# A fused four-layer kernel: the third cross attention turned by halves with its transposed tiles moved to the scalar engine, and the last layer's hidden tile quantised in two parts with its block maxima taken early

## The chip, the cores and the metric

The kernel runs on one core of one Trainium2 chip. The metric is the device time of one execution in microseconds (us), the median over the runs. Engines are named as in the profile: PE is the tensor engine (PEld its weight loads), DVE the vector engine, ACT the scalar engine, POOL GpSimd, SP the engine that issues the DMAs.

## The reference

The reference is a stack of four layers on x (8 batches of 128 rows by 512 columns, f32). Each layer is a layer norm, a cross attention on the context `ctx_4096`, a gated residual add, a layer norm, a feed-forward part and another gated add. Only two of these eight parts matter here:

```python
# third cross attention: k = v = context, q = layer norm of x, each 8 batches of c = 128 by n = 512
scores = jnp.einsum('bcn,bcm->bnm', k, q) / jnp.sqrt(jnp.float32(input_dim))
attn = jax.nn.softmax(scores, axis=-1)
out = jnp.einsum('bnm,bcm->bcn', attn, v)

# last feed-forward part (layer 3): I = 1376 hidden columns, blocks of 16, the last 128 columns quantised twice
g = jnp.maximum(jnp.max(jnp.abs(h)) / (448.0 * 6.0), 1e-08)          # one maximum over the whole hidden tensor
s = jnp.maximum(jnp.max(jnp.abs(vb), axis=-1, keepdims=True) / 448.0, 1e-08)   # per block of 16
q = (vb / s).astype(jnp.float8_e4m3fn).astype(jnp.float32) * s
q1 = _fp8_block_qdq(outl); q2 = _fp8_block_qdq(outl - q1)            # the last 128 columns
y = Am @ Wd.T * gm
```

## The kernel before

All engines run one program each, a list of nine stages (four cross attentions, four feed-forward parts, one preparation of weights), and a barrier of all engines stands between two stages. Inside a stage the order on every engine is written out by hand; the engines meet on semaphores. Most loops go over the 8 batches, in pairs of two (`pairs`), so that the double buffers have fixed addresses. SBUF is one slab; `view(offset, n)` cuts tiles out of it.

**Third cross attention** (`sp_x2`, `pe_x2`, `act_x2`, `dve_x2`, lines 1343 to 1456). Per batch, SP loads the context tile and its transpose into one of two buffers each (L1359, L1360), the load for batch b waiting until the product of batch b-2 is done (L1366). PE makes four score tiles of 128 by 512 (L1383, each in its own bank), DVE takes the negated row maximum (`mx`, L1429), ACT the exponential with its row sum (L1409), DVE the reciprocal of the sum and the scaling (`en`, L1433 and L1435). PE turns the four tiles with 16 transposes (L1391) through banks 2 and 3, DVE copies each turned tile out (`et`, L1439), and PE multiplies them with the transposed context (`product`, L1374, 4 products). DVE adds the result to X (L1419) and takes the moments for the next norm (L173). PE's order is: scores of b, product of b-1, the four turns of b. DVE's is: norm of b+1, the maxima and scalings of b, add of b-1, the four copies of b. A stage end waits for the last add.

**Last feed-forward part** (`dve_f3`, `act_f3`, `pe_f3`, lines 1595 to 1852). In its first half PE computes gate and up for three column chunks per batch (L1803), ACT the silu (L1751), DVE the product of both into the hidden tile H (L1689) and, per batch, the largest magnitude of a row of H (L1692, one number per row). DVE also normalises and quantises the input (`middle`, `low`, `quant`). A chunk of PE may start once DVE is through with the chunk two before it (L1800). When all 8 batches are there, the maximum of all rows and partitions is taken (L1708, and POOL at L1504), and `dve_scale` works the global scale out. In its second half, for each batch, DVE quantises H (`quant8`, L1624 to L1661, called at L1714): block maxima of 1376 columns (L1639), scales and their reciprocals (L1642 to L1649), multiply (L1651), rounding to fp8 in four instructions (`round8`, L1615 to L1621), multiply back (L1655), and the same again on the last 128 columns (from L1635). A drain stands behind nearly every instruction. PE turns the 11 blocks of columns (`turn_h`, L1827) into banks 0 to 2, ACT copies them out (L1766, L1768), PE multiplies with the down weights (`down`, L1834, 11 products of 512 columns, the last with 96 rows), and DVE adds (L1719). PE's order is: down of b, then turn of b+1. SP stores the result of each batch.

An f32 matmul stands as two MATMUL records in the trace, so four products of 512 columns are eight of them.

Of the kernel before, what the change touches and what calls it, by code (L numbers as in the profile page):

```python
# [22 lines left out]
ds = bass.ds  # L23
# [59 lines left out]
def build(nc, t, out):  # L83
    ctx = ExitStack()
    with ctx:
# [1258 lines left out]
        x2_c = [view(take(D), D) for _ in range(2)]  # L1344
        x2_cT = [view(take(D), D) for _ in range(2)]
# [9 lines left out]
        s2_T, s2_ET, s2_Y = sem("x2_T"), sem("x2_ET"), sem("x2_Y")  # L1355

        def sp_x2(sp):
            def load(b, u):
                sp.dma_start(x2_c[u], t["ctx"][ds(b, 1)].rearrange("a p n -> p (a n)")).then_inc(s2_c[u], 16)  # L1359
                sp.dma_start(x2_cT[u].rearrange("p (k n) -> p k n", k=KC), t["ctxT"][:, :, ds(b * P, P)])\  # L1360
                  .then_inc(s2_c[u], 16)
            load(0, 0)
            load(1, 1)

            def later(b, u):
                sp.wait_ge(s2_Y, b - 1)  # L1366
                load(b, u)
            pairs(sp, 2, B, later)

        def pe_x2(pe):  # L1370
            def product(b, u):
                pe.wait_ge(s2_ET, b * KC + KC)
                for m in range(KC):
                    mm = pe.matmul(bank[:, 4 + u, :], x2_cT[u][:, m * P:(m + 1) * P], x2_ET[u][:, m, :],  # L1374
                                   start=(m == 0), stop=(m == KC - 1))
                mm.then_inc(s2_Y, 1)

            def batch(b, u, first=False):
                pe.wait_ge(s2_xn, b + 1)
                pe.wait_ge(s2_c[u], b * 16 + (32 - 16 * u))  # L1380

                def scores(q):
                    pe.matmul(x2_S[q], x2_c[u][:, q * P:(q + 1) * P], x2_xn[u],  # L1383
                              start=True, stop=True).then_inc(s2_S, 1)

                def turn(q):
# [13 lines left out]
            batch(0, 0, True)  # L1400
            pairs(pe, 1, B - 1, batch)
            batch(B - 1, 1)
            product(B - 1, 1)

        def act_x2(act):
            def batch(b, u):
                for q in range(KC):
                    act.wait_ge(s2_mx, b * KC + (q + 1))
                    act.activation(x2_E[q], x2_S[q], ACT.Exp, bias=x2_nm[q], accum_out=x2_sm[q])  # L1409
                    act.drain().then_inc(s2_E, 1)  # L1410
            pairs(act, 0, B, batch)

        def dve_x2(dve):
            dve_stats(dve, float(P) ** -0.5)
            norm(dve, x2_xn[0], 0, rstd2).then_inc(s2_xn, 1)

            def add(b, u):
                dve.wait_ge(s2_Y, b + 1)
                dve.scalar_tensor_tensor(out=Xb(b), in0=bank[:, 4 + u, :], scalar=tg(2), in1=Xb(b),  # L1419
                                         op0=ALU.mult, op1=ALU.add)  # L1420
                dve_moments(dve, b)

            def batch(b, u, first=False, last=False):
                if not last:
                    norm(dve, x2_xn[1 - u], b + 1, rstd2).then_inc(s2_xn, 1)

                def mx(q):
                    dve.wait_ge(s2_S, b * KC + (q + 1))
                    dve.tensor_reduce(x2_nm[q], x2_S[q], AX.X, ALU.max, negate=True).then_inc(s2_mx, 1)  # L1429

                def en(q):
                    dve.wait_ge(s2_E, b * KC + (q + 1))
                    dve.reciprocal(x2_rc[q], x2_sm[q])  # L1433
                    dve.drain()
                    dve.tensor_scalar(x2_E[q], x2_E[q], x2_rc[q], None, ALU.mult).then_inc(s2_EN, 1)  # L1435

                def et(q):
                    dve.wait_ge(s2_T, b * KC + (q + 1))
                    dve.tensor_copy(x2_ET[u][:, :, q * P:(q + 1) * P],  # L1439
                                    bank[:, 2 + q % 2, :].rearrange("p (m n) -> p m n", m=KC)).then_inc(s2_ET, 1)  # L1440
                mx(0)
                mx(1)
                en(0)
                mx(2)
                en(1)
                mx(3)
                en(2)
                en(3)
                if not first:
                    add(b - 1, 1 - u)  # L1450
                for q in range(KC):
                    et(q)
            batch(0, 0, first=True)
            pairs(dve, 1, B - 1, batch)
            batch(B - 1, 1, last=True)
# [152 lines left out]
        s3_Q, s3_QT, s3_QTo, s3_Y, s3_X = sem("f3_Q"), sem("f3_QT"), sem("f3_QT_out"), sem("f3_Y"), sem("f3_X")  # L1608
        CH = [(0, 512), (512, 512), (1024, I3 - 1024)]
# [376 lines left out]
```

## Time and profile before

| what | value |
|---|---|
| median of 3 runs | 2192.56 us (2185.75 to 2193.37) |
| the profiled execution's own time | 2191.6 us |
| its span in the profile | 2189.8 us |
| mean granted clock of PE in it | 0.927 |
| PE busy | 1845.2 us, 84% |
| DVE busy | 1288.0 us, 59% |
| ACT busy | 573.8 us |
| the third cross attention | about 877 to 981 us |
| the last feed-forward part | about 1846 us to the end; its second half from about 2036 us |

The profile's page gives busy time per engine, then the chain of work that ended last: from the last instruction back, at each step to what released it. That chain is what a change has to shorten. Queries of the trace give the same for a stretch, the instructions in order of time, and groups of equal instructions with their mean duration.

### The profile page before, as it was taken

To read this page: it belongs to the slowest core of one execution; us is meant where nothing else is said; L and a number is where in the kernel's file an instruction comes from. 1 tells how busy PE (TensorE), PEld (TensorE's weight loads), DVE (VectorE), ACT (ScalarE), POOL (GpSimd) and SP (SyncE) were. 2 spreads that over 40 slices of the span, in tenths; PEclk is the share of its full clock that TensorE was granted. 3 is DMA by queue.
4 is the path that set the end of the run, shared out by engine and by line. 5 is a ranking of instruction groups with operands and counts; after the bars stand their busy time and mean duration, and the time that the engine had idled before them with its cause. 6 is when DMAs were issued, how large, how long until landed. Compare 5 with 4: busy or idle time off the path is not lost.

```text
span 2189.8 us, 24333 instructions
## 1 busy us (share of the span) xinstructions
PE 1845.2 (84%) x7976; PEld 1251.0 (57%) x7976; DVE 1288.0 (59%) x2170; ACT 573.8 (26%) x1774; POOL 379.2 (17%) x300
## 2 busy tenths in 40 slices
PE   5999676999999998778789999899898954999577
PEld 2555353666767675335567677677676734555233
DVE  5899765363636374774563553644636565554785
ACT  1555363131313121222131231322313212111000
POOL 1444231210101000001421303213112132000000
PEclk9899786999999999899799999999999977999788
DMA  4000200001010101120011111111111032000000
GB/s 184 0 0 0 73 2 0 22 1 36 0 36 0 59 13 39 48 82 1 13 45 58 45 38 35 54 53 40 42 61 45 10 93 65 0 0 0 5 15 19
DMA packets 26113, 73.07 MB, mean 33 GB/s; under 512 B 3400, under 2 KB 8840, under 8 KB 22872
## 3 DMA queue, kind: packets, MB, share of 16 engines
q1 hardware_dynamic: 21432, 58.49, 7.8%
q0 software_dynamic: 4640, 14.09, 2.3%
q8 instruction: 19, 0.31, 0.1%
q14 instruction: 22, 0.18, 0.0%
HBM read 64.84 MB, written 7.73 MB: 33 GB/s over the span
## 4 chain that ended last, share of the span: by engine, by line
PE 59%; DVE 20%; issue 6%; DVEq 5%; ACT 3%; ACTq 3%; DMA 2%; POOL 2%; SPq 0%; POOLq 0%
PE bank L71 29%; PE bank L1803 7%; PE bank L893 4%; PE bank L836 4%; PE bank L1189 3%; DVE slab L1084 2%; PE bank L871 2%; DVE small L424 2%; ACTq L956 2%; PE bank L1383 2%; DVE small L1076 1%; PE bank L1374 1%; DVEq L431 1%; PE bank L1834 1%; DVE slab L1107 1%
## 5 line engine op out<-in xcount | busy, mean ns | idle before, releaser
L71 PE MATMUL bank<-x_part,x_part 128*128 128x512 f32 (+2 forms) x2176 | 619.6, 405 | 10.2 <-DVE X L1125 10.1
L71 PEld LDWEIGHTS bank<-x_part,x_part 128*128 128x128 f32 (+2 forms) x2176 | 401.7, 188 | 121.5 <-DVE X L1125 22.7
L986 POOL TENSOR_TENSOR x_part<-slab,x_part 128x2048 fp32r<-128x2048 f32 (+5 forms) x50 | 158.2, 3182 | 407.3 <-ACTq L923 406.5
L953 ACT ACTIVATE slab<-bank,small 128x128 f32<-128x128 f32 (+1 forms) x384 | 149.3, 401 | 187.3 <-DVE small L1076 186.1
L71 PE MATMUL bank<-x_part_-4096_65,x_part 128*128 128x512 f32 x512 | 165.7, 402 | 9.1 <-DVE slab L1055 7.4
L893 PE MATMUL bank<-slab 128*96 128x512 f32 (+1 forms) x256 | 129.7, 608 | 48.1 <-DVE slab L1107 48.1
L1803 PE MATMUL bank<-slab 128*128 128x512 f32 (+1 forms) x384 | 151.0, 550 | 0.7 <-ACT slab L1742 0.7
L836 PEld LDWEIGHTS bank<-slab 96*128 96x128 f32 (+1 forms) x1024 | 127.6, 193 | 25.4 <-issue 24.2
L1076 DVE TENSOR_REDUCE small<-bank 128x4 f32<-128x512 f32 (+1 forms) x96 | 83.1, 866 | 96.6 <-PE bank L836 96.5
L836 PE MATMUL bank<-slab 96*128 96x128 f32 (+1 forms) x1024 | 130.9, 276 | 0.0
L71 PE MATMUL bank<-x_part_-4096_49,x_part 128*96 128x512 f32 x384 | 124.6, 399 | 1.7 <-DVE x_part L1031 1.7
L1055 DVE TENSOR_SCALAR slab<-bank,cols 128x512 f32<-128x512 f32 x64 | 48.0, 751 | 130.6 <-PE bank L71 130.2
L1125 DVE SCALAR_TENSOR_TENSOR X<-bank,tcol,X 128x512 f32<-128x512 f32 x96 | 71.8, 748 | 86.7 <-PE bank L71 86.7
L71 PEld LDWEIGHTS bank<-x_part_-4096_65,x_part 128*128 128x128 f32 x512 | 98.1, 192 | 34.2 <-DVE slab L1055 7.9
L1803 PEld LDWEIGHTS bank<-slab 128*128 128x128 f32 x384 | 72.8, 191 | 72.4 <-issue 58.9
L373 ACT ACTIVATE slab<-bank,small 128x128 f32<-128x128 f32 x256 | 90.4, 365 | 89.8 <-DVE small L424 89.8
L943 ACT ACTIVATE slab<-bank 96x512 f32<-96x512 f32 (+1 forms) x32 | 19.0, 595 | 347.7 <-PE bank L71 347.1
L1084 DVE TENSOR_TENSOR slab<-slab,small 128x512 f32<-128x512 f32 (+1 forms) x96 | 103.8, 1081 | 7.2
L696 POOL TENSOR_TENSOR slab<-slab,small 128x512 f32<-128x512 f32 (+1 forms) x24 | 25.5, 1062 | 447.0 <-DVE slab L692 447.0
L871 PE MATMUL bank<-eye,slab 128*128 128x128 f32 x512 | 74.8, 280 | 30.7 <-DVE slab L1084 30.6
L1834 PE MATMUL bank<-slab 128*128 128x512 f32 (+1 forms) x176 | 88.9, 666 | 12.1 <-ACTq L1769 12.1
L922 ACT ACTIVATE x_part<-slab 128x2048 fp32r<-128x2048 f32 (+5 forms) x50 | 62.9, 1306 | 119.0 <-DMA slab<-in_wo 108.8
(240 smaller groups left out, 2798.8 us busy)
## 6 DMA issues: line engine op xcount, KB each, us to landing
slab<-in_wq SPq DMA_DIRECT2D x8, 1024.0 KB, 4.8
slab<-in_wo SPq DMA_DIRECT2D x8, 1024.0 KB, 4.8
slab<-in_ctx SPq DMA_DIRECT2D x16, 256.0 KB, 2.7
slab<-in_ctxT SPq DMA_DIRECT2D x2, 2048.0 KB, 7.6
quantised_gate_up<-slab SPq DMA_DIRECT2D x16, 256.0 KB
slab<-in_wq SPq DMA_DIRECT2D x4, 768.0 KB, 4.3
slab<-in_wo SPq DMA_DIRECT2D x4, 768.0 KB, 5.6
X<-in_x SPq DMA_DIRECT2D x2, 1024.0 KB, 6.7
```

What stands on the lines that cost most here:

```text
L71: mm = pe.matmul(to, l, r, start=first and i == 0, stop=last and i == 2)
L373: act.activation(x0_E[r][:, h * P:(h + 1) * P], bank[:, r, h * P:(h + 1) * P], ACT.Exp, bias=nm0[r][:, h:h + 1], accum_out=sm0[r][:, h:h + 1])
L836: mm = pe.matmul(bank[:, 2 * (b % 2) + at // 512, at % 512:at % 512 + P], qT[0:HD, h, b * P:(b + 1) * P], kT[0:HD, s, b * P:(b + 1) * P], ...
L871: mm = pe.transpose(T[:, s, h * P:(h + 1) * P], Eb[b % 2][:, h * nk + s * P:h * nk + (s + 1) * P], eye[:, :])
L893: mm = pe.matmul(O_[0:HD, :], v[:, s, b, :], ET[b % 2][:, s * 512:(s + 1) * 512], start=(s == 0), stop=(s == nsrc - 1))
L953: act.activation(Eb[b % 2][:, at:at + nk], bank[:, 2 * (b % 2) + at // 512, at % 512:at % 512 + nk], ACT.Exp, bias=nm[b % 2][:, h:h + 1], ...
L986: pool.tensor_tensor(low_[0:n], w[0:n], high[0:n].bitcast(F32), ALU.subtract)
L1076: dve.tensor_reduce(nm[b % 2], flat(S[b % 2]).rearrange("p (h n) -> p h n", h=G), AX.X, ALU.max, negate=True).then_inc(s_mx, 1)
L1084: dve.tensor_tensor(e3, e3, rc[b % 2].unsqueeze(2).to_broadcast([P, G, nk]), ALU.mult).then_inc(s_EN, 1)
L1125: dve.scalar_tensor_tensor(out=X[:, b * D:(b + 1) * D], in0=Y_, scalar=tg(L), in1=X[:, b * D:(b + 1) * D], op0=ALU.mult, op1=ALU.add).then ...
L1803: mm = pe.matmul(bank[:, 4 + 2 * r + s_, 0:w], f3_AT[u][:, k * P:(k + 1) * P], w_[:, k, at:at + w], start=(k == 0), stop=(k == KC - 1))
L1834: mm = pe.matmul(bank[:, 6 + u, :], f3_HT[u][0:h, i * P:(i + 1) * P], wdT[0:h, i, :], start=(i == 0), stop=(i == IT - 1))
```

## The change

Third cross attention:
- The context is loaded once for all 8 batches into one tile by two DMAs of four batches each, issued right behind the load of its transpose `cT`, one barrier earlier, and nothing in the stage's loop is loaded. The transposed context is read out of `cT`, which was already being loaded there.
- The four copies of turned tiles (`et` on DVE) become four copies on ACT (`turned`), mixed with the exponentials of the next batch.
- PE's order becomes: turns 0 and 1 of batch b, scores 0 of b+1, turn 2, scores 1, turn 3, scores 2, scores 3, product of b. The product also waits for the add of b-2. PE's loop over batches 1 to 6 is written out.
- DVE's norm is made two batches ahead instead of one, between `en(2)` and `en(3)`; the add of b-1 stands behind `en(3)`.

Last feed-forward part:
- In the first half, the row maximum over 1376 columns (L1692) becomes 86 block maxima per batch, with their floor and reciprocal, kept for all 8 batches in `h_scale` and `h_inv` (688 columns each). The block maxima, scales and reciprocals of 1376 columns are gone from the second half.
- The rounding of four DVE instructions becomes one magnitude on ACT (`ACT.Abs`, scaled by 2^20) and two `scalar_tensor_tensor` on DVE. The last 128 columns are done likewise.
- DVE hands a batch to PE in two steps: the first nine column blocks are there once the main part is done (`first_part`), the last two when the second quantisation is (`second_part`). `divide` of batch b+2 stands between.
- The turned tiles of batch b go to banks 0 to 2 or 3 to 5 by turns ("banks of their own"), and the turn of batch b+1 stands inside the product of batch b, before its last two column blocks.
- The add of b-2 stands behind `second_part(b)`, instead of the add of b behind the quantisation of b+1.

The diff, cut to what the prediction speaks of:

```diff
+        x2_c = view(27000, B * D)
...
         def sp_x2(sp):
-            def load(b, u):
-                sp.dma_start(x2_c[u], t["ctx"][ds(b, 1)].rearrange("a p n -> p (a n)")).then_inc(s2_c[u], 16)
...
-            pairs(sp, 2, B, later)
+            for half in range(2):
+                sp.dma_start(x2_c.rearrange("p (b n) -> p b n", b=B)[:, half * 4:half * 4 + 4, :],
+                             t["ctx"].rearrange("b p n -> p b n")[:, half * 4:half * 4 + 4, :]).then_inc(s2_c[half], 16)
...
         def pe_x2(pe):
...
+                turn(0)
+                turn(1)
                 for q in range(KC):
-                    scores(q)
-                if not first:
-                    product(b - 1, 1 - u)
-                for q in range(KC):
-                    turn(q)
+                    if not last:
+                        scores(q)
+                    if q < 2:
+                        turn(q + 2)
+                pe.wait_ge(s2_ET, b * KC + KC)
+                if not first:
+                    pe.wait_ge(s2_X, b + (n2_X - 1))
+                for m in range(KC):
+                    mm = pe.matmul(bank[:, 4 + u, :], cT[:, m, ds(b * P, P)], x2_ET[u][:, m, :],
+                                   start=(m == 0), stop=(m == KC - 1))
...
+            for b in range(2, B - 1):
+                batch(b, b % 2)
...
         def act_x2(act):
...
+            def batch(b, u):
+                turned(b, u, 0)
+                turned(b, u, 1)
+                exp(b + 1, 0)
+                turned(b, u, 2)
+                exp(b + 1, 1)
+                turned(b, u, 3)
+                exp(b + 1, 2)
+                exp(b + 1, 3)
...
         def dve_x2(dve):
...
-                for q in range(KC):
-                    et(q)
```

```diff
                 dve.drain()
-                dve.tensor_reduce(f3_am[:, ds(b, 1)], H[:, ds(b * I3, I3)], AX.X, ALU.max, apply_absolute_value=True)
+                dve.tensor_reduce(largest, blocks(H[:, ds(b * I3, I3)]), AX.X, ALU.max, apply_absolute_value=True)
+                dve.drain()
+                dve.tensor_scalar(inverse, largest, 1e-30, None, ALU.max)
+                dve.drain()
+                dve.reciprocal(inverse, inverse)
...
-            dve.tensor_reduce(f3_mx, f3_am, AX.X, ALU.max).then_inc(s3_am, 1)
+            dve.tensor_reduce(f3_mx, h_scale, AX.X, ALU.max).then_inc(s3_am, 1)
             dve_scale(dve, f3_gm, f3_rgm, 2)
+            dve.tensor_scalar(f3_cap, f3_rgm, 1e8, None, ALU.mult)
...
+            dve.tensor_scalar(h_inv, h_inv, 448.0, f3_cap, ALU.mult, ALU.min)
...
+            def divide(b, u):
+                dve.tensor_tensor(blocks(h_U[u]), blocks(H[:, ds(b * I3, I3)]), each(h_inv[:, ds(b * NB3, NB3)], P, NB3),
+                                  ALU.mult).then_inc(s3_U, 1)
+            def rounded(v, M):
+                dve.scalar_tensor_tensor(out=v, in0=M, scalar=1.5 * 2.0 ** 14, in1=v, op0=ALU.max, op1=ALU.add)
+                dve.drain()
+                dve.scalar_tensor_tensor(out=M, in0=M, scalar=1.5 * 2.0 ** 14, in1=v, op0=ALU.max, op1=ALU.subtract)
+                dve.drain()
+            def first_part(b, u, first):
+                dve.wait_ge(s3_M, b + (n_M + 1))
+                rounded(h_U[u], h_M[u])
+                if not first:
+                    dve.wait_ge(s3_QT, b - 1)
+                dve.tensor_tensor(blocks(h_A[u]), blocks(h_M[u]), each(h_scale[:, ds(b * NB3, NB3)], P, NB3),
+                                  ALU.mult).then_inc(s3_Q, 1)
+                dve.drain()
+            def outlier(b, u):
+                dve.scalar_tensor_tensor(out=h_O[u], in0=H[:, ds(b * I3 + (I3 - SEL), SEL)], scalar=f3_rgm,
+                                         in1=h_A[u][:, I3 - SEL:I3], op0=ALU.mult, op1=ALU.subtract)
+                dve.drain()
+                dve.tensor_reduce(h_os[u], blocks(h_O[u]), AX.X, ALU.max, apply_absolute_value=True)
+                dve.drain()
+                dve.tensor_scalar(h_os[u], h_os[u], 1.0 / 448.0, 1e-8, ALU.mult, ALU.max)
+                dve.drain()
+                dve.reciprocal(h_oi, h_os[u])
+                dve.drain()
+                dve.tensor_tensor(blocks(h_O[u]), blocks(h_O[u]), each(h_oi, P, SEL // BLK), ALU.mult).then_inc(s3_O, 1)
+            def second_part(b, u):
+                dve.wait_ge(s3_OM, b + (n_OM + 1))
+                rounded(h_O[u], h_OM[u])
+                dve.tensor_tensor(blocks(h_OM[u]), blocks(h_OM[u]), each(h_os[u], P, SEL // BLK), ALU.mult)
+                dve.drain()
+                A = h_A[u][:, I3 - SEL:I3]
+                dve.tensor_tensor(A, A, h_OM[u], ALU.subtract).then_inc(s3_Q, 1)
+            def last(b, u, first=False, more=True):
+                first_part(b, u, first)
+                outlier(b, u)
+                if more:
+                    divide(b + 2, u)
+                second_part(b, u)
+                if not first:
+                    add(b - 2, u)
...
         def act_f3(act):
...
+            def magnitude(b, u):
+                act.wait_ge(s3_U, b + (n_U + 1))
+                act.activation(h_M[u], h_U[u], ACT.Abs, scale=2.0 ** 20).then_inc(s3_M, 1)
...
-            pairs(act, 0, B, QT_out)
+            def hidden(b, u, more=True):
+                outlier_magnitude(b, u)
+                if more:
+                    magnitude(b + 2, u)
+                QT_out(b, u)
...
         def pe_f3(pe):
             def turn_h(b, u):
-                pe.wait_ge(s3_Q, b + 1)
+                pe.wait_ge(s3_Q, b * 2 + 1)
                 for i in range(IT):
+                    if i == (I3 - SEL) // P:
+                        pe.wait_ge(s3_Q, b * 2 + 2)
...
             def down(b, u, first=False, more=True):
                 pe.wait_ge(s3_QTo, b + 1)
+                if not first:
+                    pe.wait_ge(s3_X, b - 1)
                 for i in range(IT):
+                    if i == IT - 2 and more:
+                        turn_h(b + 1, 1 - u)
...
             sp.dma_start(cT, t["ctxT"]).then_inc(s_cT, 16)
+            sp_x2(sp)
             sp.wait_ge(s_bar, 4 * 4)
-            sp_x2(sp)
             sp_x3(sp)
```

## Rows read from the trace of the kernel before

**Rows 1.** The profile's page: the chain that ended last, shares by engine.

```profile
PE 59%; DVE 20%; issue 6%; DVEq 5%; ACT 3%; ACTq 3%; DMA 2%; POOL 2%; SPq 0%; POOLq 0%
```

**Rows 2.** Stretches: length, busy PE, PEld, DVE, ACT, POOL; clock, DMA share, GB/s.

```profile
877.00:981.00 104.00, 80.95 (x256) 40.46 (x256) 76.93 (x171) 24.89 (x64) 1.64 (x1) 0.92 0.23 68
...
2036.00:2190.00 154.00, 104.92 (x264) 50.57 (x264) 118.91 (x189) 11.18 (x16) 0.36 (x1) 0.80 0.04 14
```

**Rows 3.** The chain, third cross attention: start, us, what.

```profile
895.45 3.45 PE bank L1374 x8
...
902.82 5.33 PE bank L1383 x8
...
912.30 3.37 DMA slab<-in_ctxT
...
915.72 3.70 PE bank L1383 x8
...
923.57 3.08 DMA slab<-in_ctxT
...
974.99 3.71 PE bank L1374 x8
```

**Rows 4.** Waits of SP: us in total, times, longest.

```profile
SPq L1359 <- PE bank L1374: 72.3, 6, 18.9
```

**Rows 5.** Groups by line and shape: busy us, mean ns, idle before; last row from the chain.

```profile
L1439 DVE COPY slab<-bank 128x512 f32<-128x512 f32 x18 | 11.5, 682 | 1.1 <-PE bank L1391 1.1
L1217 ACT ACTIVATE slab<-bank 128x512 f32<-128x512 f32 x16 | 9.6, 597 | 30.3 <-PE bank L1167 30.2
L1409 ACT ACTIVATE slab<-bank,small 128x512 f32<-128x512 f32 x16 | 11.0, 688 | 35.2 <-DVE small L1429 35.2
...
1945.27 0.44 PE bank L1776 x4
```

**Rows 6.** In order of time, first half of the last part, DVE and PE.

```profile
1963.35 0.75 DVE L1689 SCALAR_TENSOR_TENSOR slab<-bank,small,slab 128x512 f32 x1 [0.31 <-issue]
...
1966.73 4.90 PE L1803 MATMUL bank<-slab 128*128 128x352 f32 x16
```

**Rows 7.** Groups by line and shape, second half of the last part.

```profile
L1655 DVE TENSOR_TENSOR slab<-slab,small 128x1376 f32<-128x1376 f32 x8 | 12.7, 1593 | 0.6
L1617 DVE TENSOR_SCALAR slab<-slab 128x1376 f32<-128x1376 f32 x8 | 7.0, 877 | 0.6
L1646 DVE RECIPROCAL small<-small 128x86 f32<-128x86 f32 x8 | 5.5, 691 | 0.6
L1766 ACT ACTIVATE slab<-bank 128x1280 f32<-128x1280 f32 x8 | 9.9, 1237 | 128.8 <-PE bank L1827 128.8
```

**Rows 8.** In order of time, second half of the last part: its start.

```profile
2036.39 0.16 DVE L1708 TENSOR_REDUCE small<-small 128x1 f32<-128x8 f32 x1
...
2037.83 1.59 DVE L1639 TENSOR_REDUCE small<-slab 128x86 f32<-128x1376 f32 x1
...
2049.79 0.35 DVE L1635 SCALAR_TENSOR_TENSOR slab<-slab,small 128x128 f32<-128x128 f32 x1
...
2051.47 0.23 DVE L1615 TENSOR_SCALAR slab<-slab 128x128 int32<-128x128 int32 x1
...
2053.62 2.58 PE L1827 MATMUL bank<-eye,slab 128*128 128x128 f32 x11 [20.19 <-DVE slab L1660]
...
2057.70 12.45 PE L1834 MATMUL bank<-slab 128*128 128x512 f32 x22 [1.51 <-ACTq L1769]
```

**Rows 9.** In order of time, the same half: the second product and the last.

```profile
2072.87 9.71 PE L1834 MATMUL bank<-slab 128*128 128x512 f32 x22 [1.51 <-ACTq L1769]
...
2174.08 12.29 PE L1834 MATMUL bank<-slab 128*128 128x512 f32 x22 [1.51 <-ACTq L1769]
```

**Rows 10.** Waits in the same half: us in total, times, longest.

```profile
PE bank L1827 <- DVE slab L1660: 36.0, 7, 20.2
```

**Rows 11.** Groups of ACT: the table loads inside the last part.

```profile
L1751 ACT ACT_TABLE_LOAD x3 | 3.8, 1283 | 0.1
```

More of the change, by code:

```diff
@@ new lines, in pe_x2, with exp, turned @@
+            batch(0, 0, first=True)
+            batch(1, 1, first=True)
+            for b in range(2, B - 1):
+                batch(b, b % 2)
+            batch(B - 1, 1, last=True)
+        def act_x2(act):
+            def exp(b, q):
+                act.wait_ge(s2_mx, b * KC + (q + 1))
+                act.activation(x2_E[q], x2_S[q], ACT.Exp, bias=x2_nm[q], accum_out=x2_sm[q])
+                act.drain().then_inc(s2_E, 1)
+            def turned(b, u, q):
+                act.wait_ge(s2_T, b * KC + (q + 1))
+                act.activation(x2_ET[u][:, :, q * P:(q + 1) * P],
+                               bank[:, 2 + q % 2, :].rearrange("p (m n) -> p m n", m=KC), ACT.Copy).then_inc(s2_ET, 1)
+            def batch(b, u):
+                turned(b, u, 0)
[6 more added lines that the diff above has]
+                exp(b + 1, 3)
+            for q in range(KC):
+                exp(0, q)
+            batch(0, 0)
+            pairs(act, 1, B - 1, batch)
+            for q in range(KC):
+                turned(B - 1, 1, q)
@@ L1419, in add @@
                 dve.scalar_tensor_tensor(out=Xb(b), in0=bank[:, 4 + u, :], scalar=tg(2), in1=Xb(b),
-                                         op0=ALU.mult, op1=ALU.add)
+                                         op0=ALU.mult, op1=ALU.add).then_inc(s2_X, 1)
                 dve_moments(dve, b)
[L1423 to L1448, printed above, removed]
-                if not first:
-                    add(b - 1, 1 - u)
-                for q in range(KC):
-                    et(q)
@@ L1453, in dve_x2, with mx, en @@
-            batch(0, 0, first=True)
-            pairs(dve, 1, B - 1, batch)
-            batch(B - 1, 1, last=True)
+            def mx(b, q):
+                dve.wait_ge(s2_S, b * KC + (q + 1))
+                dve.tensor_reduce(x2_nm[q], x2_S[q], AX.X, ALU.max, negate=True).then_inc(s2_mx, 1)
+            def en(b, q):
+                dve.wait_ge(s2_E, b * KC + (q + 1))
+                dve.reciprocal(x2_rc[q], x2_sm[q])
+                dve.drain()
+                dve.tensor_scalar(x2_E[q], x2_E[q], x2_rc[q], None, ALU.mult).then_inc(s2_EN, 1)
@@ new lines, in batch @@
+            def batch(b, u, add_behind=True, norm_ahead=True):
+                mx(b, 0)
+                mx(b, 1)
+                en(b, 0)
+                mx(b, 2)
+                en(b, 1)
+                mx(b, 3)
+                en(b, 2)
+                if norm_ahead:
+                    norm(dve, x2_xn[u], b + 2, rstd2).then_inc(s2_xn, 1)
+                en(b, 3)
+                if add_behind:
+                    add(b - 1, 1 - u)
+            batch(0, 0, add_behind=False)
+            pairs(dve, 1, B - 3, batch)
@@ L1720, in add @@
                                          op0=ALU.mult, op1=ALU.add).then_inc(s3_X, 1)
-            quant_h(0, 0)
-            def last(b, u):
-                quant_h(b + 1, 1 - u)
-                add(b, u)
-            last(0, 0)
-            pairs(dve, 1, B - 1, last)
+            divide(0, 0)
+            dve.tensor_scalar(h_scale, h_scale, f3_rgm, -1.0 / 448.0, ALU.mult, ALU.mult)
+            dve.drain()
+            dve.tensor_scalar(h_scale, h_scale, -1e-8, None, ALU.min)
+            dve.drain()
+            def last(b, u, first=False, more=True):
[6 more added lines that the diff above has]
+                    add(b - 2, u)
+            first_part(0, 0, True)
+            outlier(0, 0)
+            divide(1, 1)
+            second_part(0, 0)
+            divide(2, 0)
+            last(1, 1, True)
+            pairs(dve, 2, B - 2, last)
+            last(B - 2, 0, more=False)
+            last(B - 1, 1, more=False)
+            add(B - 2, 0)
             add(B - 1, 1)
@@ L1838, in pe_f3 @@
             turn_h(0, 0)
-            def both(b, u):
-                down(b, u)
-                turn_h(b + 1, 1 - u)
-            both(0, 0)
-            pairs(pe, 1, B - 1, both)
-            down(B - 1, 1)
+            down(0, 0, True)
+            down(1, 1, True)
+            pairs(pe, 2, B - 2, down)
+            down(B - 2, 0)
+            down(B - 1, 1, more=False)
         def sp_f3(sp):
```

77 lines of the change are left out of this document (44 added, 33 removed).

## The prediction

> **What bounds the kernel now.** I read the chain of waits first, since only what lies on it can shorten the run. PE carries 59% of it and DVE 20% [rows 1]. Two stretches matter for this change, and they have different limits.
>
> In the third cross attention the chain goes through PE and a DMA by turns: products, then a DMA of the transposed context, then the scores of the next batch [rows 3]. The load of a batch is issued when the product of two batches before is done, so SP waits on PE six times, 72.3 us in all [rows 4]. Scores follow each other from 902.82 to 915.72, 12.9 us, and to the landing at 926.65 (923.57 + 3.08), 10.9 us: 12 us a batch. The long period has its eight score records in 5.33 us, the short one in 3.70 [rows 3]: PE stood idle before it and its clock fell, the granted clock of the stretch is 0.92 [rows 2]. Engines are not full: per batch DVE is busy 76.93 / 8 = 9.6 us, ACT 24.89 / 8 = 3.1 us [rows 2].
>
> In the second half of the last part DVE bounds: PE waited for its last instruction 36.0 us [rows 10], DVE is busy 118.91 of 154 us at a PE clock of 0.80 [rows 2]. Its quantisation of one batch takes from 2037.83 to 2053.6 [rows 8], 15.7 us, and with the add the period is (2174.08 - 2057.70) / 7 = 16.6 us [rows 8, 9].
>
> **Part 1, the third cross attention.** Loads: they go from the loop to a barrier earlier. Two DMAs, issued while PE works through the feed-forward part; the DMA row shows 3.37 us for a 256 KB tile, the 2 MB tile has over 50 us until it is wanted. Cost zero; if it landed late, PE would start late once, by a few us. SP passes the next stage's weight loads earlier too, into memory that this stage doesn't touch.
>
> PE per batch at full clock: the product 3.45 us (895.45), four score tiles the same eight records, 3.45, and 4 turns of four transposes each, 0.44 [rows 5], 1.76. Sum 8.66 us. The order puts one wait in: the product wants all four turned tiles from ACT. From the start of a batch, PE has score 0 done at 2 x 0.44 + 0.86 = 1.74; DVE's maximum takes 0.69 (no longer than its copy, 0.68 [rows 5]), so 2.5; exponential 0.69 [rows 5] with its sum and drain 0.9, so 3.4; the copy of turn 2 0.6 [rows 5], 4.0; the second exponential 0.9, 4.9; the copy of turn 3 0.6, 5.6. PE itself would be ready at 1.76 + 3.45 = 5.2. So the product starts at 5.6 and ends at 9.1; with hand-overs between engines I take 9.3. DVE loses four copies, 2.7 us, and is at 6.9; ACT gains 4 x 0.6 and is at 5.5. Neither bounds; the norm two batches ahead and the add behind have slack of over 2 us. The last batch has no scores: turns and copies 3.2 us, product 3.45, 6.65.
> The first product ends at 898.90 as before (895.45 + 3.45); then 6 x 9.3 + 6.65 gives 961.35, where the last product now ends at 978.70 (974.99 + 3.71) [rows 3]. **Gain 17.3 us.** Bounds: at 8.66 a batch 21, at the best period of now (10.9) 7.7. The written-out loop on PE has no row of its own; the stage before it is written out too and runs without gaps, zero to 2 us.
>
> **Part 2, first half of the last part.** The reduce over 1376 columns costs the same with 86 results (1.59 us [rows 8]) as with one. Added per batch: the floor, about 0.2, the reciprocal 0.69 [rows 7], two drains, register work: 1.1 to 1.3 us. DVE then does the next norm and quantisation later, and the first chunk's product (1963.35 to 1964.10) with it. PE wants that before its chunk at 1966.73 [rows 6]: 2.6 us of slack against 1.3. Cost zero in the loop, and at most 8 x 1.3 = 10 us were the slack not there. After the last batch it is exposed: 1.1 us, and the maximum over 688 columns instead of 8 takes about 0.8 (half of 1.59) instead of 0.16. Together 1.8 us.
>
> **Part 3, second half.** Fill: the first quantising instruction stood at 2037.83, now 2039.6. Then a small product 0.2, `h_inv` over 688 columns 0.5 (0.877 for 1376 [rows 7]), at 2040.4 `divide` 1.59, 2042.0; the magnitude on ACT 1.24 x 1376/1280 = 1.33 and hand-overs, 2043.5 (two scalings of 688 lie beside it). Now `scalar_tensor_tensor` on 1376 columns in SBUF: no row. Its lower end is a tensor_tensor, 1.59 [rows 7]; the 128-wide one takes 0.35 [rows 8]; the upper end is 2.0, the 0.75 for 512 columns from PSUM [rows 6] in proportion. I take 1.65, as both share the per-column rate of the tensor_tensor row. Each drain adds 0.08. So rounding 3.46, multiply back 1.67 (2048.6), the outlier's five steps 1.68 (2049.79 to 2051.47 [rows 8]), `divide` of the next 1.55, second part four small steps 1.5: 2053.4, where it is 2053.6 today [rows 8]. Nothing is won in the fill.
> PE has nine blocks turned by then; two turns and the copy out (1.5 us from last turn to product [rows 8]) start the first product at 2055.5.
> Steady DVE batch: 3.46 + 1.67 + 1.68 + 1.55 + 1.5 + add 0.75 and register work = 10.7 us, against 16.6. Steady PE batch: 22 records at 0.43 = 9.43 (9.71 in the row with its tail [rows 9]) and 11 turns at 0.11 = 1.2 [rows 5], 10.65. The copy out wants 1.5 us [rows 8] behind the last turn, and four records, 1.72 us, stand there now: hidden. ACT has 0.3 + 1.33 + 1.5 = 3.2 us a batch; the magnitude of b+2 is done before the last turns of b. I take 10.8.
> So: first product 12.45 as now (cold) and 1.2 of turns, to 2069.2; six of 10.8, to 2134.0; the last 9.43, 2143.4. It now ends at 2186.37 (2174.08 + 12.29 [rows 9]). **Gain 43.0 us.** Bounds: 10.65 a batch gives 44; 11.5 (at 2.0 for each rounding step) 38.8.
>
> **Sum.** 17.3 + 43.0 = 60.3 us. The profiled execution's 2191.6 (span 2189.8 and 1.8 around it) becomes 2131.3; the median of the runs is 1.0 above that execution, so 2132.
>
> **A table on ACT.** `ACT.Abs` stands nowhere in the trace. Table loads of 1.28 us do, inside a loop of the last part [rows 11], where Silu and Copy change. If Abs and Copy made ACT load at each change, the copy out would take 2.8 instead of 1.5, 1.1 more than its cover, 7 x 1.1 = 8 us: 2140. If it loads once, nothing. The Trainium skill, ScalarE: Activation LUTs, section on table sets, says that copy, identity and abs are in every set; by that rule none is loaded for them. No row here shows it for Abs.
>
> **The rivals.**
> (a) *The clock stays where it is.* Products in the last part now take 12.45 or 12.29 us as often as 9.71 [rows 8, 9], since PE idles up to 4 us before them. For it: DVE at 10.7 and PE at 10.65 are so close that PE will wait a little each batch. Against: a wait of some tenths, against some us now, and the first half of this part runs without a fall. If products kept 12.4, the period is 13.7, 7 x 2.9 = 20 us given back: 2152.
> (b) *The clock falls and stays down: slower.* Each product at half clock is 22 x 0.86 = 18.9 us, the turns 2.58 as in the cold row [rows 8], 21.5 a batch: the last product ends at 2055.5 + 7 x 21.5 + 18.9 = 2224.9, 38.5 later than now, less 17.3, so 2214. It decides from a period of 18.7 on. For it only that six banks are turned through with small waits in each batch; against it the same density in the first half. The Trainium skill, TensorE: Matmul & The Clock Gate, section on psum-queue depth-cycling, speaks for it: it tells of a kernel that cycled through PSUM banks with micro-idles between groups and whose clock went up and down. By that rule the time is between (a) and (b). The trace doesn't agree so far, as rows 3 show the fall only behind waits of DMA or DVE.
> (c) *ACT doesn't keep up in the cross attention.* The exponential's wait behind a turned copy and DVE's maximum make a ring; at 10.9 a batch the gain there is 7.7: 2142.
> (d) *The change doesn't do what it says:* if `second_part` waits for the copy out on ACT (both in one queue), the turn of b+1 comes after the product instead of amid it: 1.7 us more a batch, 12 us: 2144.
>
> **Chances.** Forecast 0.70; table loads 0.07; (a) 0.08; (c) 0.06; (d) 0.05; (b) 0.03; 0.01 for no gain at all by something else. The range from 2122 to 2152 takes in both better ends (4 + 1 us, and 4 us of spread as the runs before show) and all cases but (b). About 0.5% (11 us) is what a measurement of this kernel can tell from no change; only (b) and the nameless case miss it: faster 0.95, same 0.02, slower 0.03.
>
> **What would show it.** No DMA in the chain between 880 and 960, scores about 9.3 us apart, granted clock there near 1. L1692's successor with 86 results at 1.59, no new wait of PE on the product of H. In the second half, products all near 9.4 us, 10.8 apart, PE's wait on DVE under 1 us a batch, the rounding at 1.65. Wrong: a period above 12 in either loop, products at 12 us, table loads between Abs and Copy, or a first product of the down weights later than 2055.5 - 17.3 = 2038.2.

## The result, and the profile after

The changed kernel takes 2125.1 us (median of 4 runs, 2124.2 to 2126.3), beside 2191.95 us of the kernel before (4 runs): a ratio of 0.971, interval 0.969 to 0.973. The forecast was 2132 with a range of 2122 to 2152. The profiled execution took 2125.33 us, its span is 2123.5.

The page's chain by engine, beside [rows 1]:

```profile
PE 63%; DVE 17%; issue 6%; DVEq 4%; ACT 3%; ACTq 3%; POOL 2%; DMA 1%; POOLq 1%; SPq 0%
```

PE's share rose from 59 to 63% and DVE's fell from 20 to 17%: the second half of the last part turned from DVE to PE, and the attention from a DMA to a path through DVE and ACT, as the rows below show. The stretches of [rows 2] at their new places (length, then busy PE, PEld, DVE, ACT, POOL; clock, DMA share, GB/s):

```profile
878.00:962.00 84.00, 74.10 (x256) 37.28 (x256) 55.92 (x133) 41.63 (x96) 1.64 (x1) 0.96 0.09 35
...
2030.00:2122.00 92.00, 87.22 (x255) 41.79 (x255) 65.52 (x103) 22.80 (x30) 0.00 (x0) 0.96 0.05 20
```

In the cross attention DVE went from 77 busy us to 56 and ACT from 25 to 42; PE's records are as many and shorter, since its clock rose from 0.92 to 0.96. Two batches of it in the chain (start, us, what), which answer to [rows 3]:

```profile
920.55 0.82 ACTq L1409
...
921.62 0.61 ACT slab L1413
...
922.27 3.70 PE bank L1391 x8
925.97 0.87 PE bank L1377 x8
926.84 0.87 PE bank L1369 x2
927.74 0.70 DVE small L1445
928.47 0.69 ACT slab L1408
...
931.36 3.70 PE bank L1391 x8
```

No DMA is left. From product to product (L1391) it is 9.09 or 9.23 us by turns, 9.16 in the mean, and the chain leaves PE after score 0 (L1369): maximum (L1445), exponential (L1408), a copy, the second exponential, the copy of turn 3 (L1413), product. That is the ring that the prediction worked out, with ACT in it.

The chain of the second half of the last part, beside [rows 8, 9]:

```profile
2032.13 1.24 ACT slab L1860
...
2033.61 9.60 PE bank L1948 x18
2043.21 1.20 PE bank L1937 x11
2044.41 9.50 PE bank L1948 x22
2053.91 1.20 PE bank L1937 x11
2055.11 9.58 PE bank L1948 x22
```

Nothing but PE from the first product on: products (L1948) with their turns (L1937) are 10.70 to 10.78 us apart, where DVE had set 16.6. Groups of the same half by shape (busy us, mean ns, idle before):

```profile
L1754 DVE SCALAR_TENSOR_TENSOR slab<-slab 128x1376 f32<-128x1376 f32 x8 | 12.7, 1593 | 0.6
...
L1752 DVE SCALAR_TENSOR_TENSOR slab<-slab 128x1376 f32<-128x1376 f32 x8 | 12.7, 1585 | 0.3 <-ACT slab L1852 0.3
...
L1852 ACT ACTIVATE slab<-slab 128x1376 f32<-128x1376 f32 x8 | 10.8, 1350 | 15.4 <-DVE slab L1747 15.3
...
L1738 DVE TENSOR_REDUCE small<-slab 128x1 f32<-128x688 f32 x1 | 0.9, 870 | 0.1
```

The rounding step that no row showed takes 1.59 us, no more than a tensor_tensor. The magnitude takes 1.35, and no table load stands in this half. DVE starts the same instruction 10.4 us apart (10.3 at the next batch):

```profile
2062.85 1.58 DVE L1752 SCALAR_TENSOR_TENSOR slab<-slab 128x1376 f32<-128x1376 f32 x1
...
2073.25 1.58 DVE L1752 SCALAR_TENSOR_TENSOR slab<-slab 128x1376 f32<-128x1376 f32 x1
```

so it has some 0.4 us a batch in hand beside PE's 10.77. The first half of the part did not grow:

```profile
1964.22 0.75 DVE L1713 SCALAR_TENSOR_TENSOR slab<-bank,small,slab 128x512 f32 x1 [0.31 <-issue]
...
1966.53 4.90 PE L1911 MATMUL bank<-slab 128*128 128x352 f32 x16
```

The chunk's product ends at 1964.97, 1.56 us before PE's chunk begins, against 2.63 us in [rows 6]: the block maxima took 1.07 us of the slack and nothing of the time.

### The profile page after: what moved, and what is told of

It reads as the page before. It is cut to its first block, busy times and chain, and to the rows that moved or that the text cites. A ratio compares the mean times of both kernels' runs of the same rounds, so it can differ in the third digit from the quotient of the medians.

```text
span 2123.5 us, 24133 instructions
## 1 busy us (share of the span) xinstructions
PE 1821.0 (86%) x7976; PEld 1239.4 (58%) x7976; DVE 1233.4 (58%) x2086; ACT 604.7 (28%) x1822; POOL 379.1 (18%) x300
## 4 chain that ended last, share of the span: by engine, by line
PE 63%; DVE 17%; issue 6%; DVEq 4%; ACT 3%; ACTq 3%; POOL 2%; DMA 1%; POOLq 1%; SPq 0%
PE bank L71 30%; PE bank L1911 7%; PE bank L893 4%; PE bank L1948 4%; PE bank L836 4%; PE bank L1189 3%; DVE slab L1084 2%; PE bank L871 2%; DVE small L424 2%; ACTq L956 2%; DVE small L1076 1%; PE bank L1391 1%; DVEq L431 1%; DVE slab L1107 1%; DVE slab L437 1%
## 5 line engine op out<-in xcount | busy, mean ns | idle before, releaser
L71 PEld LDWEIGHTS bank<-x_part,x_part 128*128 128x128 f32 (+2 forms) x2176 | 401.7, 188 | 121.9 <-DVE X L1125 22.7
L1911 PE MATMUL bank<-slab 128*128 128x512 f32 (+1 forms) x384 | 150.1, 548 | 0.7 <-ACT slab L1828 0.7
L373 ACT ACTIVATE slab<-bank,small 128x128 f32<-128x128 f32 x256 | 90.7, 366 | 89.8 <-DVE small L424 89.8
L893 PEld LDWEIGHTS bank<-slab 128*96 128x96 f32 (+1 forms) x256 | 41.2, 176 | 84.0 <-issue 42.1
## 6 DMA issues: line engine op xcount, KB each, us to landing
slab<-in_mask SPq DMA_DIRECT2D x1, 2048.0 KB, 10.6
```

The source lines that it names most:

```text
L71: mm = pe.matmul(to, l, r, start=first and i == 0, stop=last and i == 2)
L373: act.activation(x0_E[r][:, h * P:(h + 1) * P], bank[:, r, h * P:(h + 1) * P], ACT.Exp, bias=nm0[r][:, h:h + 1], accum_out=sm0[r][:, h:h + 1])
L893: mm = pe.matmul(O_[0:HD, :], v[:, s, b, :], ET[b % 2][:, s * 512:(s + 1) * 512], start=(s == 0), stop=(s == nsrc - 1))
L1911: mm = pe.matmul(bank[:, 4 + 2 * r + s_, 0:w], f3_AT[u][:, k * P:(k + 1) * P], w_[:, k, at:at + w], start=(k == 0), stop=(k == KC - 1))
```

## The experiments

Two stretches are compared in all runs. "Attention" is from the variance instruction (L182) ahead of the stage to the one behind it: 102.7 us before, 83.2 after. "Second half" is from the start of the last gate and up record to the end of the span: 156.8 before, 111.9 after. Each run has the kernel before measured beside it on the same chip. Runs e1 to e4 shared one chip, e5 to e8 a second, e9 to e12 a third.

**e1 and e2, each part alone.** The edits are the hunks of the change for the one part (with the move of `sp_x2`), or for the other.

> The third cross attention as in the change, the last part as before. Theory (the two parts add): the stretch from the moments' end before it to its last product takes 81.6 us as in the changed kernel, against 101.2, so 19.5 us less than before in the profile, about 2172. Rival (part of the gain in the attention comes back later, since the next stages start earlier and collide with something): less than 16 us less.

> The last part as in the change, the attention as before. Theory: from the last chunk of H to the last add 107.7 us as in the changed kernel against 152.5, so 44.9 us less than before, and with the first half of the part untouched about 2147. Rival (the loads of the attention or its shorter stage had a share in the 2 us that the changed kernel won between the two parts): 47 us less, about 2145.

e1: 2166.1 us beside 2186.7, ratio 0.990 (0.988 to 0.992), 20.6 us; attention 83.4 us. e2: 2148.5 us, ratio 0.982 (0.979 to 0.984), 38.3 us; second half 112.9. The product of both ratios is 0.972, inside the interval of the whole change: the parts add within the noise. In us they sum to 58.9, against 63.3 of the whole change in e11 and 66.9 in the first comparison; the executions of e2 alone lie 9 us apart (2144.4 to 2153.8), so a small effect of one part on the other is not excluded.

e2 took about the 2147 us that were expected, but beside its own kernel before it won 38.3 us and not 45. e1 shows one reason: its second half, whose code is the one of before, took 152.9 us, and so did e3's and e4's (152.7), not 156.8. The profile on which the sum was built had that half some 4 us longer than three other executions of the same code. The 4 us are the clock at its very end. DVE sets the pace up to the last batch, and then PE's last turn and product stand bare. In e1 they took, in order of time:

```profile
2152.98 1.42 PE L1842 MATMUL bank<-eye,slab 128*128 128x128 f32 x11 [1.54 <-DVE slab L1675]
2155.91 9.71 PE L1849 MATMUL bank<-slab 128*128 128x512 f32 x22 [1.51 <-ACTq L1784]
```

In the trace of before the same two took 2.61 and 12.29 us (the last row of [rows 9]), 3.8 us more. In turn the unchanged attention took 106.1 us in e2 and 103.9 in e9, where it was 102.7.

**e3, the context loaded ahead.** The loads move as in the change, PE's loop over the batches is written out as there, and nothing else changes.

```diff
-                pe.wait_ge(s2_c[u], b * 16 + (32 - 16 * u))
...
-                    pe.matmul(x2_S[q], x2_c[u][:, q * P:(q + 1) * P], x2_xn[u],
+                    pe.matmul(x2_S[q], x2_c[:, ds(b * D + q * P, P)], x2_xn[u],
...
-                    mm = pe.matmul(bank[:, 4 + u, :], x2_cT[u][:, m * P:(m + 1) * P], x2_ET[u][:, m, :],
+                    mm = pe.matmul(bank[:, 4 + u, :], cT[:, m, ds(b * P, P)], x2_ET[u][:, m, :],
```

> The kernel before, with the context loaded once ahead and read from there, and nothing else. Theory: the DMA leaves the chain, and the period becomes that of the engines in the old order, about 10.8 us a batch instead of 12.0: 8 to 10 us less than before. Rival (the DMA wait was the whole loss): about 9.2 us a batch, 19 us less.

2181.2 us, ratio 0.997 (0.995 to 0.999), 5.5 us and so less than the 8 to 10 expected; attention 94.3 us, 8.4 less than in the trace of before, and 11.8 less than the same code in e2 on this chip. Its chain shows what was late next:

```profile
935.99 0.75 DVE X L1413
...
937.60 0.60 DVE slab L1433
...
938.33 1.22 PE bank L1381 x8
939.56 3.44 PE bank L1373 x8
```

PE's turns 2 and 3 (L1381) wait for DVE's copies of turns 0 and 1 (L1433), which stand behind the add and the moments. Scores are 10.6 us apart (928.97 to 939.56). So the load in the loop was about half of the loss: 8.4 of 19.5 us by the trace of before, 11.8 of 22.7 by e2. The rival, that it was all of it, is out.

PE's own rows of the kernel before, in order of time, show what that half was made of:

```profile
901.38 1.23 PE L1391 MATMUL bank<-eye,slab 128*128 128x128 f32 x8 [1.62 <-DVE slab L1439]
902.82 5.33 PE L1383 MATMUL bank<-slab 128*128 128x512 f32 x8 [0.21 <-DMA slab<-in_ctxT]
...
914.08 1.23 PE L1391 MATMUL bank<-eye,slab 128*128 128x128 f32 x8 [1.62 <-DVE slab L1439]
915.72 3.70 PE L1383 MATMUL bank<-slab 128*128 128x512 f32 x8 [0.42 <-DMA slab<-in_ctxT]
```

In each batch of the loop PE already stood for DVE's copy (1.62 us), and the DMA kept it only 0 to 0.4 us more (up to 1.15 in e2). The chain, which names what came last, put the whole load in its place. The larger share is the clock: the scores took 5.33 us in every other batch, and in e3, with the same 1.62 us of idle time, 3.60 in every batch of the loop, at a granted clock of 1.00 from 900 to 935 us. Why the clock fell in one batch and not in the next, these idle times don't tell: it fell behind 1.62 and 0.21 us and held behind 1.62 and 0.42.

**e4, that and the copies on ACT, in PE's old order.**

```diff
                     act.drain().then_inc(s2_E, 1)
+                for q in range(KC):
+                    act.wait_ge(s2_T, b * KC + (q + 1))
+                    act.activation(x2_ET[u][:, :, q * P:(q + 1) * P],
+                                   bank[:, 2 + q % 2, :].rearrange("p (m n) -> p m n", m=KC), ACT.Copy).then_inc(s2_ET, 1)
...
-                for q in range(KC):
-                    et(q)
```

> As the one before, and the four copies of turned tiles on ACT behind its exponentials, but PE's order as before: four scores, product of the batch before, four turns. Theory A (the copies on ACT did it, the mixed order nothing): PE-bound at 9.0 to 9.3 us a batch, within 2 us of the changed kernel's attention, 18 to 20 us less than before. Theory B (the mixed order is needed): turns wait for scalings, and scores for turns, at 10.3 or more a batch, under 13 us less.

2166.8 us, ratio 0.990 (0.987 to 0.993); attention 83.9 us, against 83.4 of e1 beside it. Its chain is PE but for one copy (L1407) a batch:

```profile
930.99 0.61 ACT slab L1407
...
931.73 1.12 PE bank L1381 x8
932.85 3.44 PE bank L1373 x8
936.28 3.43 PE bank L1365 x8
```

Scores are 9.2 us apart. Theory A holds: loading ahead gave 8.4 us (11.8 by e2), the copies on ACT 10.4 more, and the mixed order of the changed kernel on top of them 0.5 to 0.7.

**e5, one set of banks.**

```diff
-                               bank[:, 3 * u:3 * u + 3, :].rearrange("p a (c n) -> p (a c) n", n=P)[:, 0:10, :], ACT.Copy)
+                               bank[:, 0:3, :].rearrange("p a (c n) -> p (a c) n", n=P)[:, 0:10, :], ACT.Copy)
...
-                    mm = pe.transpose(bank[0:h, 3 * u + i // 4, (i % 4) * P:(i % 4 + 1) * P], h_A[u][:, i * P:i * P + h], eye[:, :])
+                    mm = pe.transpose(bank[0:h, i // 4, (i % 4) * P:(i % 4 + 1) * P], h_A[u][:, i * P:i * P + h], eye[:, :])
```

> The changed kernel with the turned tiles of every batch in banks 0 to 2. Theory: the turn of b+1 stands behind the wait for the copy out of b anyway, so banks of their own are worth nothing: within 1 us of the changed kernel, period 10.8. Rival (PE writing and ACT reading the same banks in short succession costs): 0.5 us a batch or more, 3 us and up.

2124.3 us; second half 112.1 us against 111.9. The chain has the numbers of the changed kernel:

```profile
2063.74 1.20 PE bank L1937 x11
2064.94 9.57 PE bank L1948 x22
```

Banks of their own are worth nothing here: `down(b)` waits for the copy out of b before it starts, so the three banks are free when the turn of b+1 comes.

**e6, the turn behind the whole product.**

```diff
                 for i in range(IT):
-                    if i == IT - 2 and more:
-                        turn_h(b + 1, 1 - u)
...
                 mm.then_inc(s3_Y, 1)
+                if more:
+                    turn_h(b + 1, 1 - u)
```

> The changed kernel with the turn of b+1 behind the whole product of b instead of before its last two column blocks. Theory: the copy out, 1.5 us, is bare again in each batch: period 12.3 instead of 10.8, about 10.5 us slower than the changed kernel, PE's clock full. Rival of the clock: the 1.5 us of idle time bring the products to 12.4 us: period about 15, 30 us slower. Rival of DVE (DVE bounds at 10.7 anyway and hides it): under 3 us.

2138.1 us, 13.8 more than e5 beside it; second half 124.0 us, 12.1 more than the changed kernel.

```profile
2064.45 9.71 PE bank L1946 x22
2074.15 1.22 PE bank L1937 x11
...
2075.39 1.24 ACT slab L1860
...
2076.94 9.71 PE bank L1946 x22
```

The copy out stands bare and the period is 12.5 us. The products behind the first stay at 9.71 us, so the rival of the clock is out here, and the rival of DVE too: the run is 13.8 us slower, not under 3, and DVE has only 10.4 us of work a batch.

**e7, the rounding back on DVE**, and the magnitudes gone from ACT.

```diff
-                dve.scalar_tensor_tensor(out=v, in0=M, scalar=1.5 * 2.0 ** 14, in1=v, op0=ALU.max, op1=ALU.add)
+                dve.tensor_single_scalar(M.bitcast(I32), v.bitcast(I32), 0x7F800000, ALU.bitwise_and)
                 dve.drain()
-                dve.scalar_tensor_tensor(out=M, in0=M, scalar=1.5 * 2.0 ** 14, in1=v, op0=ALU.max, op1=ALU.subtract)
+                dve.tensor_scalar(M, M, 2.0 ** -6, 1.5 * 2.0 ** 20, ALU.max, ALU.mult)
+                dve.drain()
+                dve.tensor_tensor(v, v, M, ALU.add)
+                dve.drain()
+                dve.tensor_tensor(v, v, M, ALU.subtract)
                 dve.drain()
```

> The changed kernel with the four-instruction rounding on DVE in place of the magnitude on ACT and two instructions. DVE gets 2.5 us more a batch and bounds, at 12.9 to 13.2 a batch. Theory with the clock kept: 15 to 18 us slower than the changed kernel, products at 9.6 us. Theory with the clock lost (PE idles 2.3 us a batch): products at 12.4, period 13.6, 20 us or more slower.

2140.2 us, 15.9 more than e5; second half 126.9, 15.0 more. DVE bounds again, its `divide` starting at 2055.10, 2068.68, 2081.96 and 2095.27, 13.3 to 13.6 us apart: against the 10.3 to 10.4 of the changed kernel the four-instruction rounding cost 3 us a batch, not 2.5. What PE made of the waits, in order of time:

```profile
2058.84 0.44 PE L1919 MATMUL bank<-eye,slab 128*128 128x128 f32 x2 [1.70 <-DVE slab L1787]
2059.11 9.74 PE L1930 MATMUL bank<-slab 128*128 128x512 f32 x22
...
2072.42 0.44 PE L1919 MATMUL bank<-eye,slab 128*128 128x128 f32 x2 [2.58 <-DVE slab L1787]
2072.69 11.30 PE L1930 MATMUL bank<-slab 128*128 128x512 f32 x22
```

After an idle time of 1.70 us the next product was full, after 2.58 (and once more after 2.31) it took 11.3. Neither theory of the clock was whole: it was lost in two of the seven later products. The run as a whole came out at the 15 to 18 us of the kept clock, since DVE set the pace.

**e8, the copy of turn 3 first.**

```diff
-                exp(b + 1, 1)
                 turned(b, u, 3)
+                exp(b + 1, 1)
                 exp(b + 1, 2)
```

> The changed kernel with ACT's copy of turn 3 ahead of the second exponential of the next batch. Theory: the product no longer waits for ACT, period 8.7 to 8.8 instead of 9.16, 2.5 to 3 us faster than the changed kernel. Rival (the ring through exponential, scaling and turn is as long): no difference, or slower by up to 3 us.

2121.4 us, 2.9 less than e5; attention 79.4 us, 3.8 less than the changed kernel.

```profile
928.12 3.43 PE bank L1391 x8
931.56 0.87 PE bank L1377 x8
932.43 0.86 PE bank L1369 x2
...
935.03 1.72 PE bank L1369 x4
936.75 3.43 PE bank L1391 x8
```

The ring is gone: PE alone, 8.63 us a batch, the 8.66 that the prediction gave as its lower bound.

**e9, the turn amid the product alone, on the kernel before.** The turned tiles have banks of their own as in the change.

```diff
-            def down(b, u):
+            def down(b, u, more=True):
                 pe.wait_ge(s3_QTo, b + 1)
                 for i in range(IT):
+                    if i == IT - 2 and more:
+                        turn_h(b + 1, 1 - u)
...
-            def both(b, u):
-                down(b, u)
-                turn_h(b + 1, 1 - u)
```

> The kernel before with PE's part of the last stage alone: the turn of b+1 inside the product of b, banks of their own, and the quantisation and the adds as before. Theory (the order on PE needs the later add): PE stands amid the product of b until b+1 is quantised, and DVE's add of b, right behind that quantisation, then waits for the turn and the last two column blocks, some 3 us a batch: 15 to 28 us slower than before. Rival (PE's order hides the copy out whatever bounds): 3 to 10 us faster than before.

2218.1 us beside 2188.3, ratio 1.014 (1.012 to 1.017): slower by 30 us, more than the 15 to 28 of the theory; second half 184.8 us. Its waits from 2060 to 2210 us (us in total, times, longest):

```profile
PE bank L1827 <- DVE slab L1660: 55.4, 7, 9.2
...
DVE X L1719 <- PE bank L1836: 36.8, 7, 6.2
```

DVE's add (L1719) waits up to 6.2 us for PE, which waits up to 9.2 us for DVE. In the chain the turn took 2.61 us and the last four records 2.00 or 3.18, where the changed kernel has 1.20 and, by its 0.43 a record, 1.7: the 3 us of the theory were worked out at full clock. The mechanism held, its price was too low.

**e10, the copies back on DVE in the changed attention.** `turned` leaves ACT, and DVE's batch becomes:

```diff
+                    et(b - 1, 1 - u, 0)
+                    et(b - 1, 1 - u, 1)
                 mx(b, 0)
+                    et(b - 1, 1 - u, 2)
                 mx(b, 1)
                 en(b, 0)
+                    et(b - 1, 1 - u, 3)
                 mx(b, 2)
```

> The changed kernel with the four copies of turned tiles of the cross attention back on DVE, one behind the other between its maxima. DVE is then busy 9.6 us a batch. Theory (DVE bounds): a period of 9.7 to 10.3 instead of 9.16, 4 to 8 us slower than the changed kernel. Rival (the order matters more than the engine): within 2 us of it.

2130.2 us, 5.3 more than e11 beside it; attention 89.8 us, 6.6 more than the changed kernel. Product ends are 9.6 to 9.7 us apart: the add and the moments keep the first copies waiting. So with the new order the engine is worth 6.6 us. The order is worth 4.5 us with the copies on DVE (94.3 in e3) and 0.5 with them on ACT (83.9 in e4): the engine counts for more, and the two don't simply add.

**e11 and e12, the changed kernel and e8 once more.**

> The changed kernel itself, beside the next one on the same chip: 2125 us, attention 83.2 us, products of the down weights 10.77 apart.

> The changed kernel with ACT's copy of turn 3 first, again with more rounds. Theory: PE-bound at 8.63 us a batch, the attention at 79.4 us against 83.2, so 3 to 4 us less than the changed kernel beside it. Rival (the lead of the first run was the state of the clock at the stage's start): under 1.5 us.

e11: 2125.0 us (ratio 0.971, 0.969 to 0.973), attention 83.0, second half 111.9. e12: 2122.9 us (ratio 0.969, 0.968 to 0.971), attention 79.6. The stretch is 3.4 us shorter, as the theory had it. Of the whole, 2.0 us show between the medians: short of the 3 to 4 expected, above the rival's 1.5, and the executions of each spread over 4 to 5 us. e8 gave 2.9 on another chip. The stretch is thus shown twice (79.4 and 79.6), its worth in the whole is 2 to 3 us. With one line moved it is the fastest version of the study.

## Why the prediction was right, point by point

- **What bounds.** DVE in the second half as read, though of PE's 36.0 us of waiting there [rows 10] 20.2 are the one wait before the first batch. The attention was read too simply. The chain names the DMA, but PE waited 1.62 us a batch for DVE's copies and only up to 0.4 more for the DMA (rows under e3). The prediction has the clock fall because PE stood idle before the scores; it stood as long before the scores that kept it. The cost was still right, since both the copies and the load left the loop.
- **Part 1, 17.3 us forecast, 19.5 measured** (102.7 less 83.2). The period was 9.16 us against 9.3 taken and 9.1 worked out, 0.8 us over six batches. The rest is the start: I kept the first product's end where it was, 21.35 us behind the last moments of the stage before (877.55), and it came 19.9 us behind them (878.50 to 898.42). Which edit gave these 1.4 us was not tried.
- **Part 2, nothing in the loop.** Held: 1.07 us of 2.63 us of slack used. The exposed end was forecast at 1.8 us; the reduction of 688 columns took 0.87.
- **Part 3, 43.0 us forecast, 44.9 measured** (156.8 less 111.9). The period of 10.8 was 10.70 to 10.78. The rounding step was sized at 1.65 and measured 1.59, and DVE's period 10.7 and 10.3 to 10.4; neither counts, as PE bounds. The largest miss, 1.1 us, is the start. The first product and the turn inside it took 9.60 + 1.20 and four records at 0.43, 12.5 us, where the forecast had 12.45 + 1.2: less of it ran at half clock. "Nothing is won in the fill" was nearly so: first product 22.0 us behind the last gate record against 24.7, 2.7 us, of which the forecast had 2.2.
- **The rest.** 66.3 us between the profiled executions less 19.5 and 44.9 leaves 1.9. It lies outside the two stretches: 0.95 us more ahead of the attention, 2.85 less behind it. The stretch from PE's first reordering product of the last part (`reorder`, L1783 before) to its first gate record took 20.0 us before and 19.0 after, and 19.0 and 20.0 in e1 and e4, whose code there is the same. The gate and up records, from first to last, took 166.0 us before and 165.2 after, and 165.2 in e1 and e3 with the old code. Both vary by themselves, and nothing of the change is needed for them.
- **Its own base, and luck.** The sum stood on one execution whose second half was 4 us longer than in e1, e3 and e4, because its last product ran cold, and whose attention was 1 to 3 us shorter than in e9 and e2. The two partly cancel, which is luck: against a usual second half, 43.0 us would have been forecast as 39. The median gain beside e11 is 63.3 us, that of the first comparison 66.9; my 60.3 is a little low against both.
- **Rivals.** (a) did not happen: products at 9.57. (b) neither, at a clock of 0.96. What the Trainium skill tells of another kernel, and I set beside it (TensorE: Matmul & The Clock Gate, psum-queue depth-cycling), finds no support here: with six banks by turns and with three (e5) products took the same 9.57 us. The period from which (b) would lose is 18.5 by its own terms, not 18.7; nothing hangs on it. (c) was half right: the ring through ACT is in the chain, at 9.16 and not 10.9; e8 takes it out. (d) did not happen; e6 shows what an uncovered copy out costs, 1.7 us a batch, as priced. Table loads: none in the attention, where Exp and Copy alternate, and none in the second half beside Abs and Copy. That is what the Trainium skill, ScalarE: Activation LUTs (table sets), has for these functions, and the magnitude's mean of 1.35 us agrees.

What stays open: how the rest of the second half's gain (44.9 less 12.1 of e6 and 15.0 of e7, 18 us) divides between the early block maxima, the hand-over in two steps and the later add. That was not tried part by part, and the effects of e6 and e7 need not add, since the bound changes engine between them. Nor was it tried whether the old order on PE would reach e8's 8.63 us a batch as well.

## What to carry to other kernels

Price each engine's work of one period and the rings between engines apart: the sum of PE's instructions gave the floor (8.66 us, reached in e8), the ring gave the time (9.1). An order that hides a copy on one engine must come with the waits that it lengthens on another: the same turn amid the product gains 12 us where DVE has time and the add stands two batches behind, and costs 30 us alone. A chain names only what came last: before a load is taken off it, look at the waits of the engine itself for what is late right beside it. Here, in the trace of before, the DMA came at most 0.4 us behind the copies; the load's removal gave about half of the gain, most of it by the clock, and four copies on an engine with time to spare the rest. And where another engine sets the pace, the clock of PE counts only at the end: a last product at 12.29 us in place of 9.71 made one profile of before 4 us too long to build on.

## What the runs showed of the hardware that was not expected

- A `scalar_tensor_tensor` on 1376 f32 columns with both tensors in SBUF and a constant for a scalar takes 1585 to 1593 ns, like a tensor_tensor (1593); the 128-wide one with a constant 287 to 292 ns, the one with a scalar from memory 352.
- The length of the idle time just before does not tell whether PE keeps its clock. In e6 and e7 idle times of 1.5 to 1.7 us left products at 9.71 and 9.74 us, and in e9 one of 2.04 us left the next at 9.66. After 2.31 and 2.58 us in e7 the product took 11.3. But in the second half of before a product took 11.67 us behind waits of 1.72 (ahead of the turn) and 1.51 us, and in e1 one took 11.39 behind 0.42 and 1.51. After the waits of 8.7 to 9.2 us of e9 eleven turns took 2.61 us against 1.36. What else decides was not tried.
- The same code gave second halves of 152.7 to 156.8 us and attentions of 102.7 to 106.1 us in different executions, with PE's clock falling in other batches; the changed code, with the clock full in its loops, gave 111.9 to 112.9 and 83.0 to 83.4.
